# Four key tiles in front of the value weights, and normalization two tiles ahead instead of three

## The diff under test

The loads of x tiles 1 to 3 are put among and behind the key weights, and the value weights wait for x tile 2. TensorE then makes transposes and keys of tiles 0 to 3, then the values of these four, with two PSUM banks more (for tiles 1 and 3) and four buffers for `sk`; the loop over the rest starts at tile 4. VectorE and ScalarE follow in the same order, and inside the loop statistics and apply run two tiles ahead. The weight jobs start at other tiles.

```diff
--- before.py
+++ after.py
@@ -30,13 +30,14 @@
 NPAIR = HC // 2
 NSPILL = 12
 NJOB = 32
-JOBS_AT_TILE = [3, 6, 10, 13, 17, 20, 24]
+JOBS_AT_TILE = [5, 8, 12, 15, 18, 21, 24]
 JOBS_AT_QUERY = [1, 4, 7, 10, 13, 16, 19, 25]
 JOBS_AT_OUT = [2, 7, 12, 17, 22, 27, 37]
 JOBS_AT_PAIR = [0, 3, 6, 9, 12, 15, 18, 21, 24, 27]
 JQ = len(JOBS_AT_TILE)
 JWO = JQ + len(JOBS_AT_QUERY)
 JUP = JWO + len(JOBS_AT_OUT)
+NFIRST = 4
 NPROD = 7
 NWC = 7
 ND = 6
@@ -187,6 +188,11 @@
         kb = [in_ring(16 + 2 * i, 2048, F32) for i in range(2)]
         ke = [in_ring(20 + 2 * i, 2048, F32) for i in range(2)]
         sk_t = [in_ring(24 + i, 1024, BF16) for i in range(2)]
+        sk_first = [at(128 + i, 1024, BF16) for i in range(NFIRST)]
+
+        def sk(st):
+            return sk_first[st] if st < NFIRST else sk_t[st % 2]
+
         v_t = [in_ring(26 + i, 1024, BF16) for i in range(2)]
         bk_bc = in_ring(28, 2048, F32)
         bv_bc = in_ring(30, 2048, F32)
@@ -362,6 +368,9 @@
         xr_in = sem("xr_in")
         y_out = [sem(f"y_out{i}") for i in range(4)]
 
+        def v_bank(st):
+            return PS[2 + st // 2] if st < NFIRST and st % 2 == 1 else ps_v
+
         def xn_dst(st):
             if st < NOWN:
                 k = st % TT
@@ -376,6 +385,8 @@
                     e.wait_ge(ident_s, 2)
                 if st >= 2:
                     e.wait_ge(fm_s, st - 1)
+                if st == NFIRST + 1:
+                    e.wait_ge(vt_s, NFIRST)
                 for dc in range(DC):
                     mm = e.transpose(ps_tr[st % 2][:, dc * 128:(dc + 1) * 128],
                                      xn_tm[st % 4][:, dc * 128:(dc + 1) * 128], ident[:])
@@ -391,16 +402,13 @@
                     first = st == 0 and kh == 0
                     final = st == NSUB - 1 and kh == KVH - 1
                     cols = slice(kh * 128, (kh + 1) * 128)
-                    e.matmul(ps_kv[:, cols], sk_t[p][:, cols], v_t[p][:, cols],
+                    e.matmul(ps_kv[:, cols], sk(st)[:, cols], v_t[p][:, cols],
                              start=first, stop=final, skip_group_check=True)
-                    mm = e.matmul(ps_ks[:, kh:kh + 1], sk_t[p][:, cols], ones_b[:, 0:1],
+                    mm = e.matmul(ps_ks[:, kh:kh + 1], sk(st)[:, cols], ones_b[:, 0:1],
                                   start=first, stop=final, skip_group_check=True)
                 mm.then_inc(kv_s, 1)
 
-            transposes(0)
-            for st in range(NSUB):
-                if 1 <= st < NSUB - 1:
-                    transposes(st + 1)
+            def keys(st):
                 xd = xn_dst(st)
                 e.wait_ge(fm_s, st + 1)
                 if st >= 1:
@@ -411,18 +419,35 @@
                     mm = e.matmul(ps_k[:, :], xd[:, dc, :], wkb[:, dc * KD:(dc + 1) * KD],
                                   start=(dc == 0), stop=(dc == DC - 1))
                 mm.then_inc(kps_s, 1)
-                if st == 0:
-                    transposes(1)
-                if st >= 1:
+
+            def values(st):
+                xd = xn_dst(st)
+                if st > NFIRST:
                     e.wait_ge(vt_s, st)
+                elif st >= 2:
+                    e.wait_ge(vt_s, st - 1)
                 for dc in range(DC):
                     if st == 0 and dc % 4 == 0:
                         e.wait_ge(wv_in[dc // 4], 16)
-                    mm = e.matmul(ps_v[:, :], xd[:, dc, :], wvb[:, dc * KD:(dc + 1) * KD],
+                    mm = e.matmul(v_bank(st)[:, :], xd[:, dc, :], wvb[:, dc * KD:(dc + 1) * KD],
                                   start=(dc == 0), stop=(dc == DC - 1))
                 mm.then_inc(vps_s, 1)
-                if st >= 1:
-                    kv_sum(st - 1)
+
+            for st in range(NFIRST):
+                transposes(st)
+                keys(st)
+            for st in range(NFIRST):
+                values(st)
+                if st >= 2:
+                    kv_sum(st - 2)
+            transposes(NFIRST)
+            kv_sum(NFIRST - 2)
+            for st in range(NFIRST, NSUB):
+                if st + 1 < NSUB:
+                    transposes(st + 1)
+                keys(st)
+                values(st)
+                kv_sum(st - 1)
 
             def query_unit(a):
                 f, c = divmod(a, 2)
@@ -671,18 +696,8 @@
             e.memset(ones_b[:], 1.0).then_inc(ones_s, 1)
             e.memset(ceps5[:], 1e-5).then_inc(ones_s, 1)
             e.memset(ceps6[:], 1e-6).then_inc(ones_s, 1)
-            ln_stats(0)
-            ln_shift(0)
-            to_features(0)
-            for st in range(1, 3):
-                ln_stats(st)
-                ln_shift(st)
-            for st in range(NSUB):
+            def key_bank(st):
                 p = st % 2
-                if st + 1 < NSUB:
-                    to_features(st + 1)
-                if st + 3 < NSUB:
-                    ln_stats(st + 3)
                 e.wait_ge(kps_s, st + 1)
                 if st == 0:
                     e.wait_ge(smalls_in, 16 * 5)
@@ -691,18 +706,54 @@
                 e.tensor_tensor(kb[p], ps_k[:, :], bk_bc, ALU.add).then_inc(kb_s, 1)
                 e.wait_ge(kb_s, st + 1)
                 e.tensor_scalar_min(ke[p], kb[p], 0.0).then_inc(kneg_s, 1)
-                if st + 3 < NSUB:
-                    ln_shift(st + 3)
+
+            def key_sum(st):
+                p = st % 2
+                e.wait_ge(ke_s, st + 1)
+                if st >= NFIRST + 2:
+                    e.wait_ge(kv_s, st - 1)
+                e.scalar_tensor_tensor(sk(st), kb[p], 0.0, ke[p],
+                                       ALU.max, ALU.add).then_inc(sk_s, 1)
+
+            def value_bank(st):
+                e.wait_ge(vps_s, st + 1)
+                if st >= 2:
+                    e.wait_ge(kv_s, st - 1)
+                e.tensor_tensor(v_t[st % 2], v_bank(st)[:, :], bv_bc, ALU.add).then_inc(vt_s, 1)
+
+            ln_stats(0)
+            ln_shift(0)
+            to_features(0)
+            for st in range(NFIRST):
+                if st + 1 < NFIRST:
+                    ln_stats(st + 1)
+                    ln_shift(st + 1)
+                key_bank(st)
+                key_sum(st)
+                if st + 1 < NFIRST:
+                    to_features(st + 1)
+            value_bank(0)
+            value_bank(1)
+            ln_stats(NFIRST)
+            ln_shift(NFIRST)
+            value_bank(2)
+            value_bank(3)
+            to_features(NFIRST)
+            ln_stats(NFIRST + 1)
+            ln_shift(NFIRST + 1)
+            for st in range(NFIRST, NSUB):
+                if st + 1 < NSUB:
+                    to_features(st + 1)
+                if st + 2 < NSUB:
+                    ln_stats(st + 2)
+                key_bank(st)
+                if st + 2 < NSUB:
+                    ln_shift(st + 2)
                 for ago, k in ((3, 0), (4, 2), (5, 3)):
                     if st - ago in JOBS_AT_TILE:
                         job_sum(JOBS_AT_TILE.index(st - ago), k)
-                e.wait_ge(ke_s, st + 1)
-                if st >= 2:
-                    e.wait_ge(kv_s, st - 1)
-                e.scalar_tensor_tensor(sk_t[p], kb[p], 0.0, ke[p],
-                                       ALU.max, ALU.add).then_inc(sk_s, 1)
-                e.wait_ge(vps_s, st + 1)
-                e.tensor_tensor(v_t[p], ps_v[:, :], bv_bc, ALU.add).then_inc(vt_s, 1)
+                key_sum(st)
+                value_bank(st)
                 if st - 3 in JOBS_AT_TILE:
                     job_sum(JOBS_AT_TILE.index(st - 3), 1)
                 if st - 5 in JOBS_AT_TILE:
@@ -1068,16 +1119,24 @@
             e.dma_start(bv_bc, bv_d[0:1, :].broadcast_to([128, KD])).then_inc(smalls_in, 16)
             e.wait_ge(ones_s, 3)
             e.activation(warm[:], ceps5[:], AF.Ln).then_inc(warm_s, 1)
-            for st in range(3):
+            ln_rstd(0)
+            ln_apply(0)
+            for st in range(NFIRST):
+                if st + 1 < NFIRST:
+                    ln_rstd(st + 1)
+                    ln_apply(st + 1)
+                e.wait_ge(kneg_s, st + 1)
+                e.activation(ke[st % 2], ke[st % 2], AF.Exp).then_inc(ke_s, 1)
+            for st in range(NFIRST, NFIRST + 2):
                 ln_rstd(st)
                 ln_apply(st)
-            for st in range(NSUB):
-                if st + 3 < NSUB:
-                    ln_rstd(st + 3)
+            for st in range(NFIRST, NSUB):
+                if st + 2 < NSUB:
+                    ln_rstd(st + 2)
                 e.wait_ge(kneg_s, st + 1)
                 e.activation(ke[st % 2], ke[st % 2], AF.Exp).then_inc(ke_s, 1)
-                if st + 3 < NSUB:
-                    ln_apply(st + 3)
+                if st + 2 < NSUB:
+                    ln_apply(st + 2)
                 for half in range(2):
                     if st - 2 - half in JOBS_AT_TILE:
                         job_sign(JOBS_AT_TILE.index(st - 2 - half), half)
@@ -1285,6 +1344,7 @@
```

(7 more changed lines are left out.)

## The computation

```python
xn = layernorm(x)                      # x: 4 x 4096 x 2048
q, k, v = xn @ Wq.T + bq, xn @ Wk.T + bk, xn @ Wv.T + bv   # 16 query heads, 4 key/value heads of 128
sq, sk = elu(q) + 1, elu(k) + 1
kv   = einsum('bhsd,bhse->bhde', sk, v)         # summed over all 4096 positions
norm = einsum('bhsd,bhd->bhs', sq, sk.sum(2))
s    = (sq @ kv / (norm + 1e-6)) @ Wo.T
h    = relu((xn @ sign(up).T) * up_scale)       # 8192 hidden
g    = silu((h @ sign(down).T) * down_scale * output_scale)
y    = x + s * g
```

## The kernel as it stood

| | before |
|---|---|
| median of the kernel's time | 2367.61 us |
| the profiled execution: its time, its span | 2370.09 us, 2368.5 us (slowest core; 2348.2 at the fastest) |
| TensorE matmul busy | 2294.9 us, 97% of the span |
| VectorE busy | 1213.9 us, 51% |
| ScalarE busy | 874.0 us, 37% |
| key products (L411), 512 matmuls | 119.3 us busy, 7.8 us idle before them |
| value products (L421), 512 matmuls | 118.2 us busy, 16.1 us idle before them |
| chain of waits, TensorE's share | 80% |

### Its profile

The page is one execution under the profiler, slowest core; times in us unless marked ns, Lnnn a source line. Parts: engine busy times, 40 slices in busy tenths (PEclk is TensorE's granted clock), DMA queues, the critical chain, the costliest instruction groups (busy, mean ns, idle before and its releaser), DMA issues.

```text
span 2368.5 us, 32440 instructions; the slowest of 8 cores (2348.2 to 2368.5 us)
## 1 busy us (share of the span) xinstructions
PE 2294.9 (97%) x11136; PEld 1056.3 (45%) x11136; DVE 1213.9 (51%) x1779; ACT 874.0 (37%) x995; POOL 177.2 (7%) x326
## 2 busy tenths in 40 slices
PE   4999999999999999999999999999999999999998
PEld 2544444444444444444444444444444444444443
DVE  3777746664123355555543563636544444356365
ACT  2444436654331566666501010036555551000001
POOL 0000101110110011111100000010000000000000
PEclk8999999999999999999999999999999999999999
DMA  8687737775889789888554454678864425345435
GB/s 198 185 177 189 147 56 111 119 120 95 146 164 230 146 163 175 154 144 136 108 182 113 123 166 129 222 163 167 166 125 85 85 55 176 113 120 152 142 84 183
DMA packets 155870, 338.50 MB, mean 143 GB/s; under 512 B 15296, under 2 KB 72640, under 8 KB 145216
## 3 DMA queue, kind: packets, MB, share of 16 engines
q0 software_dynamic: 58368, 151.02, 39.2%
q1 hardware_dynamic: 95472, 177.25, 24.7%
q10 hardware_dynamic: 1872, 8.17, 1.1%
HBM read 383.56 MB, written 74.45 MB: 193 GB/s over the span
## 4 chain that ended last, share of the span: by engine, by line
PE 80%; DMA 8%; DVE 6%; ACT 3%; issue 2%; SPq 0%; POOL 0%; DVEq 0%; ACTq 0%; POOLq 0%
PE psc L581 31%; PE psc L451 29%; PE psc L437 9%; DMA sS<-big 4%; PE psc L541 4%; DVE bn L651 2%; PE ps_k L411 2%; PE ps_v L421 2%; DMA big<-wv_cm 1%; PE psc L596 1%; DMA big<-sS 1%; DVE big L668 1%; DMA ring<-up_pre 1%; ACT ring L1114 1%; ACT big L1061 1%
## 5 line engine op out<-in xcount | busy, mean ns | idle before, releaser
L451 PE MATMUL psc<-big 128*128 128x512 bf16 x2560 | 565.9, 380 | 12.0 <-ACT big L1155 9.8
L581 PE MATMUL psc<-ring 128*128 128x512 fp8e4 x2432 | 526.2, 379 | 0.0
L451 PEld LDWEIGHTS psc<-big 128*128 128x128 bf16 x2560 | 250.4, 98 | 317.1 <-issue 18.0
L581 PEld LDWEIGHTS psc<-ring 128*128 128x128 bf16 x2432 | 238.0, 98 | 286.9
L1114 ACT ACTIVATE ring<-ring 128x2048 bf16<-128x2048 bf16 x128 | 238.5, 1909 | 28.0 <-DMA ring<-up_pre 27.9
L451 PE MATMUL psc<-big,ring 128*128 128x512 bf16 x1024 | 233.0, 381 | 2.7 <-ACT ring L1114 2.7
L774 DVE TENSOR_TENSOR big<-ring 128x1024 bf16<-128x1024 bf16 x320 | 203.2, 687 | 45.8 <-ACT ring L1114 21.1
L437 PE MATMUL psc<-big,ring 128*128 128x512 bf16 x1024 | 226.2, 379 | 0.0
L581 PE MATMUL psc<-ring,big 128*128 128x512 fp8e4 x1024 | 222.3, 379 | 0.0
L1121 ACT ACTIVATE big<-big,os_bc 128x512 f32<-128x512 f32 x64 | 42.7, 715 | 448.5 <-DVE big L866 448.5
L451 PEld LDWEIGHTS psc<-big,ring 128*128 128x128 bf16 x1024 | 100.5, 98 | 124.9 <-issue 5.3
(11 more groups left out here) (93 smaller groups left out, 1963.4 us busy)
## 6 DMA issues: line engine op xcount, KB each, us to landing
ring<-up_pre POOLq DMA_DIRECT2D x128, 512.0 KB, 10.1
ring<-dS SPq DMA_DIRECT2D x216, 256.0 KB, 3.1
big<-dn_pre POOLq DMA_DIRECT2D x20, 1024.0 KB, 10.9
big<-x_own SPq DMA_DIRECT2D x16, 1024.0 KB, 8.7
big<-x_oth SPq DMA_DIRECT2D x16, 1024.0 KB, 8.5
big<-x_own SPq DMA_DIRECT2D x64, 256.0 KB, 6.1
y<-big SPq DMA_DIRECT2D x64, 256.0 KB, 4.8
ring<-dn_pre POOLq DMA_DIRECT2D x12, 1024.0 KB, 10.2
```

The costliest lines, as they stand in the source:

```text
L451: mm = e.matmul(bank[:, :], weights[:, w_col + dc * 128:w_col + (dc + 1) * 128], acts[:, start_col + dc * step:start_col + dc * step + 512 ...
L581: mm = e.matmul(banks[t][:, :], acts[:, kk, t * 128:(t + 1) * 128], dslot[dpos(K)][:, kk * 512:(kk + 1) * 512], start=(u == 0 and kk == 0) ...
```

## Measured

New time over old: 1.0243, so slower.

The changed kernel takes 2431.42 us (median), against 2375.82 us for the kernel before, run beside it. The ratio is 1.0243, with a 95% interval of 1.0186 to 1.03: slower, and whether by more than 2% the interval leaves open. The profiled execution of after took 2425.77 us, and its slowest core spans 2424.2 us, 55.7 us more than before.

A forecast was written before the change was run, and what follows sets the result against it. TensorE was taken to pace the key and value stage, held by the loop's cycle: 71 + 26 x 9.1 + 15.3 + 5 = 328 us against 316.95, 11 us later. Forecast 2378 us, range 2362 to 2394.

The forecast's parts named there:

- the cycle of the loop: Key and value loop: transposes, copy, statistics, shift, apply, next transposes make 9.1 us a tile, against 8.12 of TensorE work.
- The term for the weight jobs: Key and value loop: weight jobs at two VectorE places were put at perhaps 5 us more in all.
- the start: From kernel start to the transposes of tile 5: forecast at 71 us instead of 75.17, 4 us gained.
- The two long terms: Parts of the loop's round: 2.30 us from transposes to statistics, 6.67 from statistics to the apply's end.
- the hand-over: Last part of the loop's round, beside 2.30 and 6.67 us: put at 0.14 us.
- value waits: Key and value stage before: TensorE's 11.2 us of waits for VectorE's value sums, forecast to vanish in the new round.
- the keys of tiles 0 to 3 are then done: At the start: these keys were to be finished when the last quarter of the value weights arrives, by 47.66 us.
- The chain from transposes 4 to transposes 5: End of the start: tile 5 is normalized only after tile 4's transposes and copy, from about 62 to 71 us.
- Nothing behind absorbed the delay: After the key and value stage: TensorE is busy throughout, so the 11 us delay was to stay whole.

## Review

### Why the prediction was wrong

The forecast was 11 us more; the measured spans differ by 55.7 us, and the ratio is 1.0243. The direction and the cycle of the loop were right. The term for the weight jobs was far too small, and the start, forecast to gain time, lost it.

The main cause is the lead of two tiles. Put into the kernel before by itself, it took 2415.18 us against 2368.51, and the key and value stage ended 46.4 us later; the whole change moved its end by 60.4. With the lead of three put back into the changed kernel, 45.0 of the 48.9 us that the loop had lost came back.

- **The cycle was sized right.** The forecast was 9.1 us from transposes to transposes instead of 8.12, by copy, statistics, key sums (it is the reading of the key products out of PSUM that stands there) and apply. Plain tiles took 9.22, and statistics moved in front of the copy brought 8.87. The two long terms, 2.30 from transposes to statistics and 6.67 from there to the apply's end, came out as put; the hand-over, 0.14 in the forecast without a row, was 0.25. With the weight jobs' long stands taken out (both halves of a job's signs done in one tile), the loop took 258.8 us against 241.8 before. These 17.0 us are what the cycle cost net: the 11.2 us of value waits are gone in it, and 2.3 belong to the slow first gap behind the start.
- **The term that failed most: "Weight jobs at two VectorE places add perhaps 5 us".** At a tile with a weight job VectorE's first job sum stood 4.5 us for ScalarE's second sign (the second half of the job's signs), which comes behind the apply, with the key sum, the copy and the next statistics queued behind it. The kernel before has the same stand (4.55 us in its trace), but with a lead of three the apply that it delays is needed a whole tile later, and TensorE stood only 1.6 us on average, for the value sum. With a lead of two the apply is the next thing that TensorE needs: stands of about 3.85 us at seven tiles. Doing both halves of the signs in one tile took 31.9 us off the loop and 30.6 us off the profiled execution's time. That is the step that failed: 31.9 us where 5 had been put. Where the 5 came from is not said (seven job sums of 0.69 us would make 4.8); the wait in front of the first sum is not in it.
- **The clock was left out.** Of the 31.9 us, about 7 x (3.85 - 0.96) = 20.2 is the longer stand. The remaining 11.7 lies in the seven gaps behind, 10.25 to 11.78 us each though TensorE stands only 0.60 us there. The transposes that open them took 1.87 us instead of 1.05 (1.63 in one), so they ran at the lower level, 1.2 GHz instead of 2.4; the mean granted clock of these gaps was 0.75 to 0.86, against 1.00 in a plain one. In the loops of the kernel before and, from tile 6 on, of the one with the lead of three put back, where TensorE stood 2.4 us at most, transposes stayed at 1.05. The Trainium skill, "TensorE: Matmul & The Clock Gate", section "HAM oscillation — how this bites in real kernels", describes a loop that goes back to the lower clock at each round's long wait, there a wait for a DMA. This trace agrees for the seven long stands, and not for the plain ones of 0.96 us, behind which the clock stayed at 1.00.
- **The start was mis-sized: "I put transposes 4 at about 62 ... transposes 5 at 71".** They came at 77.55 and 86.65 us. The step "the keys of tiles 0 to 3 are then done" took the arrival of the value weights, 47.66 us, as the limit. The values never waited for weights, but the keys ended only at 63.1 us. By the trace, x of tile 1 was there only at 29.75 us, and after it VectorE's order ties each tile to the one before: the copy of tile 2 stands behind the key sum of tile 1, and the statistics of tile 3 behind that copy. The lower clock took a share (keys of tile 1: 6.0 us instead of 3.6). No run tried another order for the start, so how the delay divides among these is not shown. The chain from transposes 4 to transposes 5 took 9.1 us, as put. So instead of 4 us gained, the start lost 11.5; the new start with a lead of three still measured 1.0055.
- **Nothing behind absorbed the delay** was right within 5 us: from the first query product on, the rest took 2046.9 us against 2051.6. The cores of one execution of the kernel before differ by more there, from 2032.8 to 2051.6.

The terms close the account: the key and value stage was to end at 328 us and ended at 377.3. The start accounts for 15.7 of the 49 us and the gaps of the loop for 33.7. Of these, 26.9 are the wait for the second sign (31.9 less the 5 that were put); the other 6.8 are plain gaps of 9.22 us and more instead of 9.1, and the slow first gap.

### What to carry to other kernels

Follow how far ahead a stage runs through every engine's program order: if the prepared tile's own chain passes through the consumer, a shorter lead makes a round whose length is the sum of all its steps, here 9.22 us where TensorE has 8.26 of work, whatever the engines' busy shares say. Then ask what else stands in that round now and then; a wait that a longer lead hid can reach the consumer. Here a stand of 4.5 us on VectorE cost TensorE 2.9 us more at the next transposes, and the clock behind it too. When work is regrouped to feed one engine earlier, check that the engines before it can make the new order at that pace.

### What was not expected of the hardware

The cost of a stand went on after it: TensorE lost 2.9 us in a job tile's stand beyond the usual 0.96, and then 1.7 us on average (11.7 over seven) in the following gap, which has a shorter stand than a plain one.

The bubble of 0.96 us repeats all along the loop. The Trainium skill, "Perfetto Trace Analysis", section "Optimization Strategy", says that the same gap repeating can mean that buffers for the next tile are lacking. Here it did not: the lead of three used the same four buffers for x and four for the normalized tiles, and in the loop the transposes no longer waited. It was the order of the work.
